# First expert's operands in product order, an early router half, and three closing steps tile by tile

## The chip, the cores and the metric

The program runs on one core of a Trainium2 chip. The metric is device time in microseconds (us), lower is better. The core's engines each run their own instruction list in order and meet only at semaphores: TensorE (PE, matrix products), VectorE (DVE), ScalarE (ACT), GpSimd (POOL, here also the issuer of the indirect DMAs) and SyncE (SP, which issues the other DMAs).

## What is computed

A gated cross-attention block and a gated mixture-of-experts block, over 16 rows of 256 tokens with 512 features:

```python
x = x + tanh(g_xattn[0]) * attention(layernorm(x), ctx, ctx, wq, wk, wv, wo, biases)   # 16 heads, causal
xt = layernorm(x).reshape(4096, 512)
scores = softmax(xt @ Wr)                       # 8 experts
G, idx = top_k(scores.T, 1024)                  # each expert takes its 1024 best tokens
h = gelu(xt[idx] @ W1[e] + b1[e])               # 512 -> 2048
X_e = h @ W2[e] + b2[e]                         # 2048 -> 512
x = x + tanh(g_ffn[0]) * scatter_add(G * X_e)
```

## The kernel before

Three phases follow each other: attention with the router (to 840 us of the profiled execution), the choice of tokens (to 884 us), and the experts (the rest). Every product of 32-bit numbers in the experts is made from a high and a low part: ACT copies a tile into a rounded `_hi` tile, DVE subtracts that from the original into a `_lo` tile, and PE adds up hi·hi, hi·lo and lo·hi. So each operand costs one ACT and one DVE instruction, and is complete only with its low part.

**Router.** The attention loop runs from -1 to `LAST` = 16. In its last step only the closing work of row 15 is left: the output projection by halves (O0, O1), layer norm by DVE, the transposes X2T0 and X2T1 of the two 128-token tiles (L781), each evacuated by ACT into `xn2T` (L473), and the logits R (L786): for each of two tiles, four products with `wr`. Each 32-bit matmul shows as two in the trace. Around these, `keep_running` (L794) puts products with no use. DVE's softmax, the store of the scores and the phase's barrier follow R.

**Choice of tokens.** A serial search by DVE, with a tiny product at each round, to 884 us. Then POOL gathers 1024 token rows, 128 to an indirect DMA.

**Expert, layer 1.** The hidden axis is cut into 16 blocks, taken by pairs (`PAIRS` = 8), and the 1024 tokens into two halves. Each pair's four block-by-half products are made by seven products in place of eight (Strassen's scheme): `PRODUCTS` names the seven, each with a weight operand (R11 to S4) and a token operand (B11, B21, B22 and the sums T1 to T4). A product is six matmuls of 512 columns at L1853. The token operands of an expert are made once, ahead of its first pair: `x_copy` (ACT, out of the transposes' banks into `xs`), `x_sum` (DVE, in place, T1 to T4), `x_high` (ACT) and `x_low` (DVE). One semaphore, `x_ready`, counts the low parts, so PE's wait for an operand is a wait for all that stand ahead of it on DVE. For expert 0 the order on DVE is B11, B21, sum T1, sum T3, B22, sum T2, sum T4, T1, T2, T3, T4; PE's second product wants T2.

DVE then prepares the weights of the second pair (`w1_sum` at L1607 to L1614, `w1_low` at L1623 to L1627, the last of which needs ACT's copy of the sums at L1393), and only then comes to `sum_of(n, 1)` (L1666), which combines the first product with the second. Of the seven, the first product is copied out of its bank by ACT (`keep_first`, L1418, `first_product`), which for pair 0 stands on ACT behind the weights of the second pair. PE waits for that copy ahead of product 3, for sum 1 ahead of product 4 (counted from 0), for sum 2 ahead of product 5.

**Expert, layer 2.** 32 steps, one for each hidden block and half; a step is 12 matmuls at L1863, three for each of four token tiles, into four banks. Its operands `h_hi`, `h_lo`, `w2_hi`, `w2_lo` lie in three slots (`RING` = 3): ACT refills the slot of step s once step s-3 is done (`slot_free`, `step_done`). The two last steps of an expert go tile by tile (`layer2_end`: step 30 and step 31 of tile 0, then of tile 1, and so on), so that tiles finish one after the other. A finished tile of the last expert goes through ACT (`y_scale`, L1445) and DVE (`y_add`, L1674) and is added to the output in DRAM by one indirect DMA of POOL (L1324).

Of the kernel before, what the change touches and what calls it, by code (L numbers as in the profile page):

```python
# [19 lines left out]
KB = D // P  # L20
TPB = SEQ // P
N = BATCH * SEQ
EXPERTS = 8
TOPK = max(4, -(-N * 2 // EXPERTS))
DI = 2048
HB = DI // P
# [126 lines left out]
def attention_phase(nc, a, out, rows_dram, ident, scores, tanh_g, psum, sb_all, sem):  # L153
    ctx = ExitStack()
    with ctx:
# [529 lines left out]
        def _(pe):  # L685
# [48 lines left out]
            def filling(what, part, i, p):  # L734
# [46 lines left out]
                        ins = pe.transpose(w[:, k * P:(k + 1) * P], rows[q][:, t, k * P:(k + 1) * P], ident[:])  # L781
                if what == "R":
                    wait_banks(pe, drained, i - 1, ("X2T0", "X2T1"), (1 - bank,))
                    for t in range(TPB):
                        for k in range(KB):
                            ins = pe.matmul(w[:, t * EXPERTS:(t + 1) * EXPERTS], xn2T[:, t, k, :], wr[:, k, :],  # L786
                                            start=(k == 0), stop=(k == KB - 1))
# [3 lines left out]
            def keep_running(fb, times):  # L791

                for n in range(times):
                    pe.matmul(O[fb % 2][:, 3 * P:4 * P], ident[:], ident[:], start=True, stop=True)  # L794

            halves_of = {}

# [17 lines left out]
            def step(i, p, h):  # L815

                halves_of["h"] = h if not p else h + 1
                for n in range(HEADS if "A" in stages(i) else 1):
                    if "A" in stages(i):
                        if n + 1 < HEADS:  # L820
                            scores_of(i, p, n + 1)
                        if i == 0 and n == 0:
                            pe.wait_ge(w_lo_done, 4 * KB)
                        turn(i, n)

                    if n > 0:
                        values_of(i, p, n - 1)
                    elif "U" in stages(i):
                        values_of(i - 1, 1 - p, HEADS - 1)
                    if n == HEADS - 1 and "P" in stages(i):  # L830
                        scores_of(i + 1, 1 - p, 0)
                    if n % HPB != 0 and i == BATCH - 1:
                        keep_running((n - 1) // HPB, 2)
                    for what, part in parts_at(i, n):
                        if i == LAST and what in ("O0", "X2T0", "X2T1", "R") and not part:
                            keep_running(KB - 1, 4)
                        if at_start(i) and what in ("K1", "V1") and not part:
                            turn_weights("wv" if what == "K1" else "wo")
                        if at_start(i) and what == "V0" and not part:
                            pe.wait_ge(w_lo_done, 3 * KB)  # L840
                        filling(what, part, i, p)
                if at_start(i):
                    scores_of(0, 0, 0)
# [334 lines left out]
R11, R12, R22, S1, S3, S2, S4 = range(7)  # L1178
B11, B21, B22, T1, T2, T3, T4 = range(7)
PRODUCTS = ((R11, B11), (S2, T2), (S1, T1), (R12, B21), (S3, T3), (R22, T4), (S4, B22))  # L1180
RING = 3


# [6 lines left out]
def expert_phase(nc, a, out, rows_dram, ident, tanh_g, raw1, raw2, w1_in, w2_in, index, b1, numbers, psum, sb_all,  # L1190
# [7 lines left out]
    with ctx:  # L1198
# [154 lines left out]
        def _(act):  # L1353
# [100 lines left out]
            for k in range(KB):  # L1454
                x_copy(0, 1, k)
            x_high(0, B22, 1, 1)
            x_high(0, T1, 0, 0)
            x_high(0, T2, 1, 1)
            x_high(0, T3, 0, 1)
# [4 lines left out]
            def first_half(e, f):  # L1464

                for p in range(PAIRS):
                    n = PAIRS * f + p
                    if p == 0 and e is not None:
                        y_scale(e, 1, 0)
                        y_scale(e, 1, 1)  # L1470
                    keep_first(n)
                    if p == 0 and e is not None:
                        y_scale(e, 1, 2)
                    if 0 < p < PAIRS - 1:
# [64 lines left out]
        def _(dve):  # L1539
# [164 lines left out]
            w1_low(0, 0, 1)  # L1704
            gates_of(0, 0)
            x_low(0, B11, 0, 0)
            x_low(0, B21, 1, 0)
            gates_of(0, 1)
            x_sum(0, T1)
            x_sum(0, T3)  # L1710
            x_low(0, B22, 1, 1)
            x_sum(0, T2)
            x_sum(0, T4)
            x_low(0, T1, 0, 0)
            x_low(0, T2, 1, 1)
            x_low(0, T3, 0, 1)
            x_low(0, T4, 1, 0)
            w1_sum(0, 1)
            w1_low(0, 1, 0)
# [90 lines left out]
        def _(pe):  # L1810
# [20 lines left out]
            def product(e, p, at):  # L1831
# [3 lines left out]
                if at == 0:  # L1835
                    pe.wait_ge(w1_ready, n + 1)
                if p == 0:
                    pe.wait_ge(x_ready, 7 * e + x + 1)
                if at < 3 and p == 0:
                    pe.wait_ge(y_scaled, 8 * e + STILES + at + 1)  # L1840
                elif at == 0:
# [47 lines left out]
                if STILES - 1 in tiles:  # L1889
                    ins.then_inc(step_done, 1)  # L1890

            def layer2_end(e, tiles):

                if 0 in tiles:
                    layer2_wait(e, STEPS - 2)
                    layer2_wait(e, STEPS - 1)
                for t in tiles:
                    for n in range(3):
                        ins = layer2(e, STEPS - 2, t, n)
                    if t == STILES - 1:  # L1900
                        ins.then_inc(step_done, 1)
                    for n in range(3):
                        ins = layer2(e, STEPS - 1, t, n)
                    ins.then_inc(y_full if t < STILES - 1 else step_done, 1)

            def place_tokens(e, n):
# [42 lines left out]
            def second_half(e, last):  # L1949

                for r in range(HB):
                    layer2_tiles(e, HB - 2 + r, (0, 1, 2, 3))
                    if not last and r in (4, 5):
                        turn_tokens(e + 1, 0, 2 * (r - 4))
                        turn_tokens(e + 1, 0, 2 * (r - 4) + 1)
                    if not last and r in (9, 10):
                        turn_tokens(e + 1, 1, 2 * (r - 9))
                        turn_tokens(e + 1, 1, 2 * (r - 9) + 1)
                if last:
                    layer2_end(e, (0, 1, 2, 3))  # L1960

            def expert(e, f):
                if e is not None:
# [23 lines left out]
```

## Time and profile before

| what | us |
|---|---|
| three runs: lowest, median, highest | 2279.57, 2279.85, 2283.48 |
| the profiled execution | 2283.31 |
| its span, first to last instruction | 2281.5 |
| PE busy (share of the span) | 2164.3 (95%) |
| DVE busy | 1409.8 (62%) |
| ACT busy | 1241.5 (54%) |
| POOL busy | 409.6 (18%) |

The mean granted PE clock is 0.975 of full speed. The four times lie at two places, about 2279.7 and 2283.4. Read the table as: PE is busy nearly everywhere; where it isn't, as in the choice of tokens, DVE runs a serial chain. Times in the following sections count from the span's start.

### The profile page before, as it was taken

To read this page: it belongs to the slowest core of one execution; us is meant where nothing else is said; L and a number is where in the kernel's file an instruction comes from. 1 tells how busy PE (TensorE), PEld (TensorE's weight loads), DVE (VectorE), ACT (ScalarE), POOL (GpSimd) and SP (SyncE) were. 2 spreads that over 40 slices of the span, in tenths; PEclk is the share of its full clock that TensorE was granted. 3 is DMA by queue.
4 is the path that set the end of the run, shared out by engine and by line. 5 is a ranking of instruction groups with operands and counts; after the bars stand their busy time and mean duration, and the time that the engine had idled before them with its cause. 6 is when DMAs were issued, how large, how long until landed. Compare 5 with 4: busy or idle time off the path is not lost. (4 is left out here: it accounts for less than half of the span.)

```text
span 2281.5 us, 37389 instructions
## 1 busy us (share of the span) xinstructions
PE 2164.3 (95%) x12327; PEld 1872.4 (82%) x12327; DVE 1409.8 (62%) x3395; ACT 1241.5 (54%) x2349; POOL 409.6 (18%) x375
## 2 busy tenths in 40 slices
PE   5999999999999962999999999999999999999997
PEld 5999999999999861788888888888888888888886
DVE  3455545555555457757757757757757757757654
ACT  3566666666666522546546546546546546546543
POOL 1222332222322121002102102102102102102102
PEclk9899999999999975999999999999999999999999
DMA  5345444454444311135335334335324334424414
GB/s 157 91 112 141 121 114 119 118 140 121 118 116 118 102 67 47 61 98 125 76 101 125 79 98 125 85 92 125 91 86 125 93 88 121 94 87 121 97 51 97
DMA packets 147728, 236.27 MB, mean 104 GB/s; under 512 B 21312, under 2 KB 54224, under 8 KB 147536
## 3 DMA queue, kind: packets, MB, share of 16 engines
q1 hardware_dynamic: 132880, 199.50, 30.1%
q0 software_dynamic: 14656, 34.37, 8.3%
q8 instruction: 100, 1.64, 0.3%
q14 instruction: 92, 0.75, 0.1%
HBM read 149.77 MB, written 33.69 MB: 80 GB/s over the span
## 5 line engine op out<-in xcount | busy, mean ns | idle before, releaser
L1863 PE MATMUL bank<-w_hi,h_hi 128*128 128x512 f32 x1024 | 401.8, 392 | 3.3 <-DVE w_lo L1634 3.3
L1863 PE MATMUL bank<-w_hi,h_lo 128*128 128x512 f32 x1024 | 398.9, 390 | 0.0
L1863 PE MATMUL bank<-w_lo,h_hi 128*128 128x512 f32 x1024 | 398.8, 389 | 0.0
L1853 PE MATMUL bank<-x_hi,w_hi 128*128 128x512 f32 x896 | 355.3, 397 | 12.4 <-DVE x_lo L1573 7.8
L1853 PE MATMUL bank<-x_hi,w_lo 128*128 128x512 f32 x896 | 350.2, 391 | 0.0
L1853 PE MATMUL bank<-x_lo,w_hi 128*128 128x512 f32 x896 | 349.8, 390 | 0.0
L523 DVE CUSTOM_DVE_ANT_0 E<-bank,mask 128x128 f32<-128x128 f32 (+1 forms) x512 | 162.2, 354 | 211.4 <-PE bank L695 209.1
L494 ACT ACTIVATE ET<-bank 128x384 f32<-128x384 f32 x256 | 124.2, 485 | 203.5 <-PE bank L704 203.3
L1863 PEld LDWEIGHTS bank<-w_hi,h_hi 128*128 128x128 f32 x1024 | 192.4, 188 | 44.8 <-DVE h_lo L1642 5.7
L1863 PEld LDWEIGHTS bank<-w_hi,h_lo 128*128 128x128 f32 x1024 | 192.3, 188 | 40.1
L1863 PEld LDWEIGHTS bank<-w_lo,h_hi 128*128 128x128 f32 x1024 | 192.4, 188 | 38.8
L1853 PEld LDWEIGHTS bank<-x_hi,w_hi 128*128 128x128 f32 x896 | 168.7, 188 | 54.4 <-DVE x_lo L1573 8.2
L1324 POOL DMA_INDIRECT out_x<-y,picks_out x64 | 113.1, 1767 | 536.1 <-DVE y L1674 505.0
L1853 PEld LDWEIGHTS bank<-x_hi,w_lo 128*128 128x128 f32 x896 | 168.7, 188 | 36.0
L1853 PEld LDWEIGHTS bank<-x_lo,w_hi 128*128 128x128 f32 x896 | 168.9, 189 | 33.6
L1634 DVE TENSOR_TENSOR w_lo<-w_raw,w_hi 128x512 fp32r<-128x512 f32 x256 | 175.5, 686 | 16.2 <-ACT w_hi L1400 15.8
L1400 ACT ACTIVATE w_hi<-w_raw 128x512 fp32r<-128x512 f32 x256 | 158.4, 619 | 9.0 <-DMA w_raw<-in_L_ffn_W 8.8
L1434 ACT ACTIVATE h_second<-h_second,b 128x512 f32<-128x512 f32 x128 | 92.6, 724 | 124.7 <-DVE h_second L1666 124.7
L704 PE MATMUL bank<-ident,E 128*128 128x128 f32 x768 | 130.4, 279 | 7.3 <-ACT E L431 5.3
L1411 ACT ACTIVATE h_hi<-h_second 128x512 fp32r<-128x512 f32 x128 | 80.9, 632 | 103.5 <-issue 83.7
L1642 DVE TENSOR_TENSOR h_lo<-h_second,h_hi 128x512 fp32r<-128x512 f32 x128 | 89.1, 696 | 76.8 <-ACT h_hi L1411 75.0
L430 ACT ACTIVATE E<-E,least 128x128 f32<-128x128 f32 x256 | 102.3, 400 | 51.2 <-DVE least L523 47.6
(238 smaller groups left out, 4638.6 us busy)
## 6 DMA issues: line engine op xcount, KB each, us to landing
w_raw<-in_L_ffn_W SPq DMA_DIRECT2D x256, 256.0 KB, 2.7
w_raw<-in_L_ffn_W SPq DMA_DIRECT2D x64, 512.0 KB, 5.0
K_stacked<-KT_hi SPq DMA_DIRECT2D x256, 64.0 KB, 2.5
Q_stacked<-QT_hi SPq DMA_DIRECT2D x256, 64.0 KB, 2.0
token_rows<-rows SPq DMA_DIRECT2D x16, 520.0 KB, 3.0
cin<-in_ctx SPq DMA_DIRECT2D x16, 512.0 KB, 4.9
xin<-in_x SPq DMA_DIRECT2D x16, 512.0 KB, 4.3
K_stacked<-KT_lo SPq DMA_DIRECT2D x128, 64.0 KB, 2.4
```

Source lines behind the costliest of these rows:

```text
L430: act.activation(E[e][:, 0:P], E[e][:, 0:P], ACT.Exp, bias=least[e][:, 0:1], scale=-1.0)
L494: act.activation(ET[n % 2][:], PT[n % 2][:, 0:3 * P], ACT.Copy).then_inc(et_done, 1)
L523: ins = dve.tensor_tensor_reduce(out=E[e][:, lo:hi], in0=S[e][:, lo:hi], in1=mask[:, (1 - t) * P:2 * P], scale=-SCALE, scalar=-MASKED, op0 ...
L704: ins = pe.transpose(PT[n % 2][:, k * P:(k + 1) * P], E[n % 2][:, k * P:(k + 1) * P], ident[:])
L1324: pool.indirect_dma_start(out=out_rows, out_offset=bass.IndirectOffsetOnAxis(ap=picks_out[th][:, t:t + 1], axis=0), in_=y[:, t, :], in_off ...
L1400: act.activation(w2_hi[s % RING][:], raw2[s % 2][:], ACT.Copy).then_inc(w2_hi_done, 1)
L1411: act.activation(h_hi[s % RING][:], src[:] if s < HB else src, ACT.Copy).then_inc(h_hi_done, 1)
L1434: act.activation(tile, tile, ACT.Gelu, bias=b1[:, bass.ds(e, 1), m]).then_inc(h_done, 1)
L1634: dve.tensor_tensor(w2_lo[s % RING][:], raw2[s % 2][:], w2_hi[s % RING][:].bitcast(F32), ALU.subtract).then_inc(w2_ready, 1)
L1642: dve.tensor_tensor(h_lo[s % RING][:], src, h_hi[s % RING][:].bitcast(F32), ALU.subtract).then_inc(h_ready, 1)
L1853: ins = pe.matmul(ACC[at][:, :], l[:, k, :], r[:, x, k, :], start=(at in OPEN and i == 0), stop=(i == 5), skip_group_check=True)
L1863: return pe.matmul((R, Q)[th][t][:, :], x[s % RING][:, cols], w[s % RING][:, :], start=(m == 0 and n == 0), stop=(m == HB - 1 and n == 2))
```

## The change

Three edits. First, expert 0: on DVE the low part of B21 moves behind that of T2, and sum T4 moves behind the low part of T3; PE's wait for a token operand of expert 0 counts by a new list (`READY_FIRST`); on ACT `keep_first(0)` moves ahead of the high parts of T1 to T4. Second, in the last attention step the four products of token tile 0's logits go ahead of the transposes X2T1. Third, the last three steps of the last expert, in place of two, go tile by tile; their waits all stand ahead of the first of them.

```diff
-                    for t in range(TPB):
+                    for t in range(1 if i == LAST else 0, TPB):
...
+            def first_logits(i):
+
+                bank, n = fill(i, "R")
+                pe.wait_ge(drained[bank], n - 1)
+                for k in range(KB):
+                    pe.matmul(W[bank][:, 0:EXPERTS], xn2T[:, 0, k, :], wr[:, k, :], start=(k == 0), stop=(k == KB - 1))
...
+                        if i == LAST and what == "X2T1":
+                            first_logits(i)
                         filling(what, part, i, p)
...
+READY_FIRST = (B11, B22, T1, T2, B21, T3, T4)
...
             x_high(0, B22, 1, 1)
+            keep_first(0)
             x_high(0, T1, 0, 0)
...
-                    keep_first(n)
+                    if n > 0:
+                        keep_first(n)
...
             x_low(0, B11, 0, 0)
-            x_low(0, B21, 1, 0)
             gates_of(0, 1)
             x_sum(0, T1)
             x_sum(0, T3)
             x_low(0, B22, 1, 1)
             x_sum(0, T2)
-            x_sum(0, T4)
             x_low(0, T1, 0, 0)
             x_low(0, T2, 1, 1)
+            x_low(0, B21, 1, 0)
             x_low(0, T3, 0, 1)
+            x_sum(0, T4)
             x_low(0, T4, 1, 0)
...
-                    pe.wait_ge(x_ready, 7 * e + x + 1)
+                    pe.wait_ge(x_ready, 7 * e + (READY_FIRST.index(x) if e == 0 else x) + 1)
...
-            def layer2_end(e, tiles):
+            def layer2_end(e, tiles, steps=2):
+                behind = [STEPS - steps + n for n in range(steps)]
                 if 0 in tiles:
-                    layer2_wait(e, STEPS - 2)
-                    layer2_wait(e, STEPS - 1)
+                    for s in behind:
+                        layer2_wait(e, s)
                 for t in tiles:
+                    for s in behind:
+                        for n in range(3):
+                            ins = layer2(e, s, t, n)
+                        if t == STILES - 1 and s < STEPS - 1:
+                            ins.then_inc(step_done, 1)
...
-                    layer2_tiles(e, HB - 2 + r, (0, 1, 2, 3))
+                    if not (last and r == HB - 1):
+                        layer2_tiles(e, HB - 2 + r, (0, 1, 2, 3))
...
-                    layer2_end(e, (0, 1, 2, 3))
+                    layer2_end(e, (0, 1, 2, 3), RING)
```

DVE at the head of the expert phase, before: `x_lo` is a low part, `xs` a sum, and the `w_sums` row begins the weights of the second pair; `h_second<-first_product,bank` is sum 1.

```order
L1573 TENSOR_TENSOR x_lo<-xs,x_hi 128x1024 x2
L1558 TENSOR_SCALAR gate_next<-h_second,tanh_g 128x4
L1595 TENSOR_TENSOR xs<-xs 128x2x512 x2
L1573 TENSOR_TENSOR x_lo<-xs,x_hi 128x1024
L1595 TENSOR_TENSOR xs<-xs 128x2x512 x2
L1573 TENSOR_TENSOR x_lo<-xs,x_hi 128x1024 x4
L1607 TENSOR_TENSOR w_sums<-w_raw 128x256
```

One low part more stood ahead, and the four last low parts followed the four sums.

The same place on DVE now (all line numbers are 12 higher).

```order
L1585 TENSOR_TENSOR x_lo<-xs,x_hi 128x1024
L1570 TENSOR_SCALAR gate_next<-h_second,tanh_g 128x4
L1607 TENSOR_TENSOR xs<-xs 128x2x512 x2
L1585 TENSOR_TENSOR x_lo<-xs,x_hi 128x1024
L1607 TENSOR_TENSOR xs<-xs 128x2x512
L1585 TENSOR_TENSOR x_lo<-xs,x_hi 128x1024 x4
L1607 TENSOR_TENSOR xs<-xs 128x2x512
L1585 TENSOR_TENSOR x_lo<-xs,x_hi 128x1024
L1619 TENSOR_TENSOR w_sums<-w_raw 128x256
```

The run of four is now B22's followers T1, T2, B21, T3; the fourth sum (T4) and its low part close the list, next to each other, ahead of the weights of the second pair.

PE at the end of the last expert, before, with slot and bank numbers (banks 0 to 3 are the token tiles; slots 2, 0 and 1 hold steps 29, 30 and 31).

```order
L1863 MATMUL bank3<-w2_hi1,h_lo1 128x512
L1863 MATMUL bank0<-w2_hi2,h_hi2 128x512 [waits w2_ready,h_ready]
L1863 MATMUL bank0<-w2_lo2,h_hi2 128x512
L1863 MATMUL bank0<-w2_hi2,h_lo2 128x512
L1863 MATMUL bank1<-w2_hi2,h_hi2 128x512
L1863 MATMUL bank1<-w2_lo2,h_hi2 128x512
L1863 MATMUL bank1<-w2_hi2,h_lo2 128x512
```

Step 29 waited for its own operands and ran over all four tiles; the wait for steps 30 and 31 stood twelve matmuls behind it.

The same place now.

```order
L1875 MATMUL bank3<-w2_hi1,h_lo1 128x512
L1875 MATMUL bank0<-w2_hi2,h_hi2 128x512 [waits w2_ready,h_ready]
L1875 MATMUL bank0<-w2_lo2,h_hi2 128x512
L1875 MATMUL bank0<-w2_hi2,h_lo2 128x512
L1875 MATMUL bank0<-w2_hi0,h_hi0 128x512
L1875 MATMUL bank0<-w2_lo0,h_hi0 128x512
L1875 MATMUL bank0<-w2_hi0,h_lo0 128x512
L1875 MATMUL bank0<-w2_hi1,h_hi1 128x512
```

The one wait, of the same two semaphores, stands ahead of step 29's first matmul and is now for the operands of step 31, in slot 1, which the instruction just above it still reads.

## Rows read from the trace of the kernel before

**Rows 1.** The page, busy time, share and instructions of PE.

```profile
PE 2164.3 (95%) x12327; PEld 1872.4 (82%) x12327; DVE 1409.8 (62%) x3395; ACT 1241.5 (54%) x2349; POOL 409.6 (18%) x375
```

**Rows 2.** Timeline, router's end: start us, us, engine, line, operation [idle before <-releaser].

```profile
832.01 0.60 ACT L473 ACTIVATE xn2T<-bank 128x512 f32<-128x512 f32 x1 [8.32 <-PE bank L781]
...
834.67 0.63 PE L781 MATMUL bank<-ident,rows 128*128 128x128 f32 x4 [1.86 <-DVE rows L601]
...
836.08 1.92 PE L786 MATMUL bank<-wr,xn2T 128*128 128x8 f32 x16
```

**Rows 3.** Timeline of PE, first pair of expert 0, products 1 to 5.

```profile
911.96 0.79 PE L1853 MATMUL bank<-x_hi,w_hi 128*128 128x512 f32 x1 [7.77 <-DVE x_lo L1573]
...
912.97 0.63 PE L1853 MATMUL bank<-x_hi,w_lo 128*128 128x512 f32 x1
...
915.53 0.63 PE L1853 MATMUL bank<-x_hi,w_lo 128*128 128x512 f32 x1
...
917.55 0.47 PE L1853 MATMUL bank<-x_hi,w_hi 128*128 128x512 f32 x1 [0.65 <-ACT first_product L1418]
...
919.04 0.47 PE L1853 MATMUL bank<-x_hi,w_hi 128*128 128x512 f32 x1
...
921.66 0.47 PE L1853 MATMUL bank<-x_hi,w_hi 128*128 128x512 f32 x1 [0.99 <-DVE h_second L1666]
```

**Rows 4.** Timeline of DVE over the same stretch.

```profile
901.24 2.36 DVE L1573 TENSOR_TENSOR x_lo<-xs,x_hi 128x1024 fp32r<-128x1024 f32 x2 [4.92 <-ACT x_hi L1376]
...
903.64 2.35 DVE L1595 TENSOR_TENSOR xs<-xs 128x1024 f32<-128x1024 f32 x2
...
907.05 2.58 DVE L1595 TENSOR_TENSOR xs<-xs 128x1024 f32<-128x1024 f32 x2
909.54 4.62 DVE L1573 TENSOR_TENSOR x_lo<-xs,x_hi 128x1024 fp32r<-128x1024 f32 x4
...
918.21 0.68 DVE L1666 TENSOR_TENSOR h_second<-first_product,bank 128x512 f32<-128x512 f32 x1
```

**Rows 5.** Timeline of ACT over the same stretch.

```profile
901.94 2.05 ACT L1365 ACTIVATE xs<-bank 128x512 f32<-128x512 f32 x4
...
908.39 2.95 ACT L1376 ACTIVATE x_hi<-xs 128x1024 fp32r<-128x1024 f32 x3 [2.28 <-DVE xs L1595]
...
916.83 0.58 ACT L1418 ACTIVATE first_product<-bank 128x512 f32<-128x512 f32 x1
```

**Rows 6.** Stretches: length, busy of PE, PEld, DVE, ACT, POOL, then PEclk.

```profile
36.20:40.00 3.80, 3.77 (x32) 3.80 (x33) 0.00 (x0) 0.58 (x2) 0.00 (x0) 1.00 0.37 93
...
56.00:59.40 3.40, 3.40 (x19) 3.40 (x17) 0.69 (x1) 1.66 (x4) 3.40 (x2) 0.50 0.41 103
```

**Rows 7.** Timeline of PE, where those two idle stretches end.

```profile
36.23 0.36 PE L731 MATMUL bank<-xnT_hi,wq_hi 128*128 128x256 f32 x1 [2.57 <-DVE xnT_lo L563]
...
55.60 0.53 PE L704 MATMUL bank<-ident,E 128*128 128x128 f32 x3 [2.78 <-ACT E L431]
```

**Rows 8.** Timeline of PE, the last 36 matmuls: the first and the last.

```profile
2259.59 0.39 PE L1863 MATMUL bank<-w_hi,h_hi 128*128 128x512 f32 x1
...
2267.53 0.39 PE L1863 MATMUL bank<-w_hi,h_lo 128*128 128x512 f32 x1
```

**Rows 9.** Timeline of DVE at the end.

```profile
2261.26 0.68 DVE L1634 TENSOR_TENSOR w_lo<-w_raw,w_hi 128x512 fp32r<-128x512 f32 x1
2264.80 0.75 DVE L1674 SCALAR_TENSOR_TENSOR y<-b,gate,y 128x512 f32<-128x512 f32 x1 [2.86 <-issue]
...
2268.89 0.75 DVE L1674 SCALAR_TENSOR_TENSOR y<-b,gate,y 128x512 f32<-128x512 f32 x1 [0.33 <-ACT y L1445]
```

**Rows 10.** Timeline of POOL at the end: the first and the last of four scatters.

```profile
2266.35 2.01 POOL L1324 DMA_INDIRECT out_x<-y,picks_out  x1 [22.44 <-DVE y L1674]
...
2272.36 1.54 POOL L1324 DMA_INDIRECT out_x<-y,picks_out  x1 [0.30 <-issue]
```

**Rows 11.** Stretch behind the last scatter's issue, the last two columns DMA share and GB/s.

```profile
2274.00:2275.00 1.00, 0.00 (x0) 0.00 (x0) 0.00 (x0) 0.00 (x0) 0.00 (x0) 0.50 1.03 164
```

More of the change, by code:

```diff
@@ L1890, in layer2_tiles @@
                     ins.then_inc(step_done, 1)
-            def layer2_end(e, tiles):
+            def layer2_end(e, tiles, steps=2):
+                behind = [STEPS - steps + n for n in range(steps)]
                 if 0 in tiles:
-                    layer2_wait(e, STEPS - 2)
-                    layer2_wait(e, STEPS - 1)
+                    for s in behind:
+                        layer2_wait(e, s)
                 for t in tiles:
[L1898 to L1903, printed above, removed]
+                    for s in behind:
[3 more added lines that the diff above has]
+                            ins.then_inc(step_done, 1)
                     ins.then_inc(y_full if t < STILES - 1 else step_done, 1)
```

## The prediction

> **What bounds the kernel now.** I began with the page's shares: PE is busy for 95% of the span [rows 1], so a gain must come out of a place where PE waits. The change touches three of these, and I read the timeline of each engine there. At the router's end PE stands in a serial chain: transposes X2T1 at 834.67, eight logit matmuls at 836.08 for 1.92 us, then DVE [rows 2]. At the head of the experts PE waits 7.77 us for a low part of DVE, then shortly for ACT's `first_product` at 917.55, then 0.99 us for sum 2 at 921.66 [rows 3]. The reader is to see one thing more in that stretch: DVE hardly rests from 901.24 to sum 1 at 918.21 [rows 4]. Its rows stand end to end (one instruction of 1024 columns every 1.14 us), and product 4 at 919.04 [rows 3] starts 0.15 us after sum 1's end, 918.21 + 0.68 = 918.89. So two chains meet at product 4: PE's own, and DVE's. At the end of the program PE runs 36 matmuls without a gap, 2259.59 to 2267.53, 0.227 us apart [rows 8], and behind them stand four scatters on POOL, from 2266.35 to 2272.36 + 1.54 = 2273.90 [rows 10], and DMA engines that are full behind that [rows 11].
>
> **Router's first half early.** Four of eight matmuls leave the end: half of 16 records in 1.92 us, minus the overlap of the last with its own tail, 8 x 0.116 = 0.93 us [rows 2]. Where they go, they wait for ACT's `xn2T`, 832.01 + 0.60 = 832.61, and take about 0.95 us, to 833.7. The transposes they stand ahead of come at 834.67, after an idle PE of 1.86 us [rows 2], so nothing of them shows; if that cover were gone they would cost what they save. No DMA is moved, and on other engines nothing. What follows (softmax on DVE, the scores' store, the barrier, the serial search on DVE) all hangs on this result, so the step gives **-0.93 us**.
>
> **Head of the experts, product 1.** I walk DVE's new order with the old durations: 1.14 us from start to start, 1.22 us to the end, 0.15 us from an ACT end to a DVE start or the reverse. Low B11 starts at 901.24 as before. Sum T1 is now next but for the small gate, and it wants the second of ACT's four copies, 901.94 + 0.48 + 0.60 = 903.0 (four in 2.05 us, [rows 5]): it starts at 903.14, not 903.64 [rows 4]. Sum T3 follows at 904.28. Low B22 at 905.42 wants ACT's high part, which stands right behind the copies that end at 901.94 + 2.05 = 903.99 [rows 5], so it is there at 905.2. Sum T2 is at 906.55, done at 907.78. Low T1 is at 907.69. ACT makes the high part of T2 from 907.9 to 908.96 (one of three in 2.95 us, [rows 5]), so low T2 starts at 909.11, ends at 910.34, and product 1 starts at 910.39, against 911.96 [rows 3]: 1.57 us earlier. ACT's `keep_first(0)` fits between the high parts of B22 and T1: 0.5 us from 905.1, for a bank that was ready at 911.96 - 7.77 = 904.19 [rows 3], and the high part of T1 is done at 906.6, still before DVE asks at 907.69. Product 3 then no longer waits for the copy of 916.83 [rows 5], at which PE stood some 0.8 us. Taken alone, PE's chain gains 1.6 + 0.8 = 2.4 us.
>
> **Head of the experts, product 4.** The other chain goes the other way. After low T2: low B21 at 910.25, low T3 at 911.39, sum T4 at 912.53, done at 913.75. Now the last low part needs ACT's high part of T4, which cannot start before the sum: 913.87 to 914.93. So low T4 starts at 915.08, where DVE was free at 913.67: an empty 1.41 us that was covered before by three low parts. It ends at 916.31. Before, the four low parts ended at 909.54 + 4.62 = 914.16 and sum 1 followed 4.05 us later, at 918.21 [rows 4], past the second pair's weights, whose order, and whose own round trip to ACT, the change leaves alone. So sum 1 comes at 920.36: the waits for the copy (0.63 us), for T2 (0.28 us) and for T4 (1.41 us), less 0.2 us that sum T4 waited for sum T2 before. Product 4 starts at 920.36 + 0.68 + 0.15 = 921.2, **2.13 us later** than at 919.04 [rows 3]. What is queued behind the wait on DVE is the second pair's weights and sums 1 to 5; who waits for sum 1 is PE. Nothing on ACT or SP is earlier for it. From product 4 on PE's work is the same, and with PE busy 95% of the time [rows 1] no later gap is large enough to take 2 us back; the earlier products 1 to 3 only lengthen the wait ahead of product 4.
>
> **The clock there.** PE's granted clock has two levels, 2.4 and 1.2 GHz. After the 7.77 us wait the matmuls came (915.53 - 912.97) / 6 = 0.427 us apart [rows 3], against 0.227 us at the end [rows 8], for at least the 3.6 us from 911.96 to 915.53. Products 1 to 3 are 18 matmuls: nine at the low pace and nine at the high one, 910.39 to 916.4; all at the low pace, to 918.1. PE is idle from there to 921.2, for 3.1 to 4.8 us. A wait of 2.78 us was followed by the low clock (0.50 over 56.0 to 59.4), one of 2.57 us was not (1.00 over 36.2 to 40.0) [rows 6, 7]. The new wait is longer than both, so I take the low clock: product 4's six matmuls cost 6 x (0.427 - 0.23) = 1.2 us more, and sum 2, for which PE waits again, hangs on them. Bounds: 0 if the clock holds, 1.8 us if nine matmuls run slow. The head sums to 2.13 + 1.18 = **+3.3 us** (2.1 to 3.9).
>
> **Three steps tile by tile.** The edit removes nothing; it reorders 36 matmuls. Its wait is now for step 31's operands ahead of step 29. These cannot be early: ACT fills step 31's slot once step 28 is done, at 2259.6, and the last of the operands, `w_lo`, ends at 2261.26 + 0.68 = 2261.94 [rows 9]. Before, steps 30 and 31 began at 2259.59 + 12 x 0.227 = 2262.31 [rows 8] and step 29 covered this. Now PE stands from 2259.6 to 2262.0, 2.4 us. Tile 0 is complete after 9 matmuls of 36 where it was after 18, 17 x 0.227 = 3.86 us after the first start became 2.4 + 0.1 + 8 x 0.227 = 4.3 us: 0.45 us later; the other tiles by 1.1, 1.8 and 2.5 us. The four scatters stand on POOL, started by the first `y`: 2264.80 + 0.75 = 2265.55, then 0.8 us to 2266.35 [rows 9, 10]. The last `y` was ready at 2268.89 + 0.75 = 2269.64 [rows 9] and its scatter came at 2272.36 [rows 10], so POOL's row of issues has 1.9 us to hide the last tile's 2.5 us. First scatter 0.45 us later, last one max(2272.36 + 0.46, 2269.64 + 2.5 + 0.8) = 2272.9: **+0.5 us**. The DMA engines are full behind it (share 1.03, [rows 11]), so the landing moves by the first scatter's 0.45 at least.
>
> **Sum.** -0.93 + 3.3 + 0.5 = +2.9 us. The profiled execution took 2283.31 us, its span 2281.5, so the same execution would give 2286.2; the median of the runs is 2279.85, 3.5 us under it, and gives **2282.8 us**.
>
> **Rivals.** (a) The tail's wait also takes the clock down. 2.4 us lies a little under the wait of 2.57 us that left it alone and not far from that of 2.78 us that didn't [rows 6, 7]. If it falls at once, tile 0's nine matmuls take 9 x 0.2 = 1.8 us more, the first scatter and with it the last move by 2.26 us in place of 0.5: -0.93 + 3.3 + 2.26 = +4.6 us, 2284.5 us, slower by just over 0.2%. It decides if the low clock comes before tile 0 is done; if it comes later, less. The Trainium skill (TensorE: Matmul & The Clock Gate, Part 1) says that the clock goes back to half rate only after the watcher has seen a whole stretch of no work, which a short wait between dense matmuls would not give; by that rule this rival is worth nothing and the time stays at 2282.8 us. The rows with 2.57 and 2.78 us are on both sides, so I keep it at 22%.
> (b) The clock holds at the head as well: +1.7 us, 2281.6 us. For it speaks the 2.57 us wait, which was not followed by the low clock [rows 6, 7]; against it that the new wait is longer by 0.5 us at the least.
> (c) DVE's empty stretches are made up (ACT's T4 part overlaps, or sum 1 isn't what product 4 waits for): product 4 stays at 919.04, -0.93 + 0 + 0.5 = -0.4 us, 2279.4 us. Against it: DVE works strictly in its listed order, and 918.89 + 0.15 = 919.04 is exact.
> (d) The change does what it sets out to do at the head: PE's own chain sets product 4, -0.93 - 2.4 + 0.5 = -2.8 us, 2277.0 us. It would need sum 1 at 916.5 on an engine that had no idle time to give before.
> (e) Both clocks fall for longer, or the lower place of the runs (3.6 us apart) isn't met again: over +4.6 us.
>
> **How the numbers follow.** Forecast 0.52, (a) 0.22, (b) 0.11, (c) 0.07, (d) 0.03, (e) 0.05. A measurement of this kernel can tell about 0.2%, 4.6 us, from no change. No case reaches -4.6 us; (a) ends at the bound, and I count four fifths of it as slower: slower 0.18 + 0.05 = 0.23, faster 0.03 for what I don't see, same 0.74. The range must hold the forecast, (a), (b), and the 3.6 us between the two places of the runs: 2280.3 to 2287.0 us.
>
> **What would show it.** Right: in the new profile, product 1 near 909.5 (all times 0.93 earlier), no wait ahead of product 3, a wait of 3 to 5 us ahead of product 4 released by `h_second` of DVE, an idle DVE of about 1.4 us ahead of the last low part, granted clock 0.5 at product 4; R's row half as long; PE idle for 2.4 us ahead of the last 36 matmuls, released by `w_lo`, and the last scatter about 0.5 us later against PE's step 28. Wrong: no DVE idle time before sum 1, or product 4 following product 3 directly (then c or d); a clock of 1.00 at product 4 (b); a clock of 0.5 in the last 5 us of PE (a).

## The result, and the profile after

| | before | after |
|---|---|---|
| median of eight runs each, taken side by side | 2282.3 us | 2289.65 us |
| lowest and highest of them | 2279.57 to 2286.93 us | 2283.71 to 2296.66 us |
| profiled execution, and its span | 2283.31 us, 2281.5 us | 2284.90 us, 2283.1 us |

The changed kernel takes 1.0029 of the time [1.0016 to 1.0041]: slower by 0.3%, and its median is outside the range that was given. The ratio, with its 95% interval in brackets, is an estimate from all runs and not the quotient of the two medians, which is 1.0032; the verdicts go by the interval. The profiled execution is 1.6 us longer, much less than the 7.35 us between the medians, so one trace can't explain the whole, and several were needed.

The page's row of busy time answers [rows 1]: nothing moved that a share could show.

```profile
PE 2165.2 (95%) x12327; PEld 1872.1 (82%) x12327; DVE 1409.4 (62%) x3395; ACT 1242.5 (54%) x2349; POOL 407.5 (18%) x375
```

**Router**, timeline of after, against [rows 2] (start us, us, engine, line, operation, idle before and its releaser):

```profile
830.18 0.60 ACT L473 ACTIVATE xn2T<-bank 128x512 f32<-128x512 f32 x1 [8.32 <-PE bank L781]
830.83 1.06 PE L801 MATMUL bank<-wr,xn2T 128*128 128x8 f32 x8
832.84 0.63 PE L781 MATMUL bank<-ident,rows 128*128 128x128 f32 x4 [0.95 <-DVE rows L601]
834.25 1.03 PE L786 MATMUL bank<-wr,xn2T 128*128 128x8 f32 x8
```

Eight of the sixteen matmuls now stand in PE's old wait for `rows`, which shrank from 1.86 us to 0.95, and the eight at the end take 1.03 us where sixteen took 1.92. From the start of X2T1 to DVE's maximum it is 2.47 us where it was 3.37: 0.90 us less.

**Head, PE.** Timeline of after, products 1 to 5 and the first layer 2 matmul, against [rows 3]:

```profile
907.48 0.79 PE L1865 MATMUL bank<-x_hi,w_hi 128*128 128x512 f32 x1 [6.23 <-DVE x_lo L1585]
...
911.86 0.39 PE L1865 MATMUL bank<-x_hi,w_hi 128*128 128x512 f32 x1
...
918.25 0.76 PE L1865 MATMUL bank<-x_hi,w_hi 128*128 128x512 f32 x1 [4.87 <-DVE h_second L1678]
918.81 0.63 PE L1865 MATMUL bank<-x_lo,w_hi 128*128 128x512 f32 x1
...
922.13 0.47 PE L1865 MATMUL bank<-x_hi,w_hi 128*128 128x512 f32 x1 [0.99 <-DVE h_second L1678]
...
931.77 0.39 PE L1875 MATMUL bank<-w_hi,h_hi 128*128 128x512 f32 x1
```

**Head, DVE and ACT.** The same stretch, against [rows 4, 5]:

```profile
898.29 1.23 DVE L1585 TENSOR_TENSOR x_lo<-xs,x_hi 128x1024 fp32r<-128x1024 f32 x1 [5.08 <-ACT x_hi L1386]
...
902.12 0.58 ACT L1428 ACTIVATE first_product<-bank 128x512 f32<-128x512 f32 x1
...
910.95 1.06 ACT L1386 ACTIVATE x_hi<-xs 128x1024 fp32r<-128x1024 f32 x1 [3.95 <-DVE xs L1607]
912.15 1.23 DVE L1585 TENSOR_TENSOR x_lo<-xs,x_hi 128x1024 fp32r<-128x1024 f32 x1 [1.32 <-ACT x_hi L1386]
...
917.42 0.68 DVE L1678 TENSOR_TENSOR h_second<-first_product,bank 128x512 f32<-128x512 f32 x1
```

The whole head stands some 3 us earlier in this execution, so I read it from its own start, that of low B11 on DVE (901.24 before, 898.29 after). From there product 1 comes after 9.19 us (before 10.72), the first copy is made long before product 3 wants it, and the last low part waits 1.32 us for ACT. Product 4 comes after 19.96 us; before it was 17.80. PE stands 4.87 us in front of it, for sum 1.

**The clock there.** Two stretches of after (length, busy time of PE, PEld, DVE, ACT, POOL, then PE's granted clock, DMA share, GB/s):

```profile
917.70:921.00 3.30, 2.75 (x6) 1.82 (x6) 0.40 (x1) 0.04 (x1) 0.00 (x0) 0.50 0.00 0
921.10:927.00 5.90, 4.91 (x22) 4.05 (x22) 4.49 (x8) 2.84 (x5) 0.00 (x0) 1.00 0.17 44
```

Product 4's six matmuls run at 1.2 GHz. In this execution it is those six alone. From the head's start to the first layer 2 matmul it is 33.48 us, against 30.06 before: +3.42 us.

**Tail.** Timeline of after, against [rows 8 to 10]: step 28's last matmul, the first and last of the 36, the operand waited for, and the first and last scatter.

```profile
2260.64 0.39 PE L1875 MATMUL bank<-w_hi,h_lo 128*128 128x512 f32 x1
2262.52 0.68 DVE L1646 TENSOR_TENSOR w_lo<-w_raw,w_hi 128x512 fp32r<-128x512 f32 x1
2263.35 0.47 PE L1875 MATMUL bank<-w_hi,h_hi 128*128 128x512 f32 x1 [2.33 <-DVE w_lo L1646]
...
2268.19 1.57 POOL L1334 DMA_INDIRECT out_x<-y,picks_out  x1 [23.09 <-DVE y L1686]
...
2271.41 0.39 PE L1875 MATMUL bank<-w_hi,h_lo 128*128 128x512 f32 x1
...
2274.41 1.54 POOL L1334 DMA_INDIRECT out_x<-y,picks_out  x1 [0.30 <-issue]
```

Before, step 28 ended with the matmul one pace ahead of [rows 8], at 2259.37. From there the first scatter was at 6.98 and is at 7.55 us, the last was at 12.99 and is at 13.77, the end of the span was at 22.12 and is at 22.44.

**The account of this execution.** Head's start 2.95 us earlier (0.90 of it the router's, the rest isn't the change's, as will be seen), head +3.42, the 1328 us between the first layer 2 matmul and step 28 +0.80, tail +0.32: +1.6 us, the difference of the spans.

### The profile page after: what moved, and what is told of

It is laid out like the page before. It is cut to its first block and busy times, and to the rows that moved or that the text cites. A ratio compares the mean times of both kernels' runs of the same rounds, so it can differ in the third digit from the quotient of the medians.

```text
span 2283.1 us, 37389 instructions
## 1 busy us (share of the span) xinstructions
PE 2165.2 (95%) x12327; PEld 1872.1 (82%) x12327; DVE 1409.4 (62%) x3395; ACT 1242.5 (54%) x2349; POOL 407.5 (18%) x375
```

## The experiments

Each kernel was compared with the kernel before on the same chip. I read each of their traces by the same three anchors: low B11's start, the first layer 2 matmul, step 28's last matmul. "Head" is the time between the first two.

**The change again, twice** (no edit to the changed kernel).

> The changed kernel itself, beside its three edits alone. Theory M (the three local terms are all there is: router -0.93, head +3.3, tail +0.5 us): +2.9 us against the kernel before, +4.6 if PE's clock falls at the tail. Theory N (one edit carries some 4 us more that the profiled execution did not show): +6 to +9 us again. Theory C (the wide scatter of the first comparison): the difference comes back nearer to +3 us.

> The changed kernel on the same chip as the one above, for a third trace of it. Low clock behind product 4 for 10.2 us again (35.8 us from low B11 to layer 2), or for 3.4 us (33.5 us); time +5 to +7 us by the first two comparisons.

Measured: 1.0026 [1.0014 to 1.0039] and 1.0014 [1.0001 to 1.0028], medians 5.1 and 5.2 us over before's. The slowdown is real: three intervals of three lie above 1. The estimates are smaller than in the first comparison, and the plain mean of the three ratios is 1.0023, or 5.2 us. So the +3 us of Theory C was not met, nor clearly the +6 to +9 us of Theory N. The head takes 35.82 and 34.82 us, not 33.48. The third trace was expected to have the low clock for 10.2 or for 3.4 us and has it for 6.8. Stretches of the first of these two traces:

```profile
913.40:916.60 3.20, 1.06 (x5) 0.55 (x3) 2.67 (x7) 1.74 (x3) 0.00 (x0) 1.00 0.00 0
916.80:926.80 10.00, 7.78 (x18) 5.67 (x19) 4.36 (x7) 2.34 (x5) 0.00 (x0) 0.50 0.09 26
927.00:930.00 3.00, 3.00 (x14) 2.48 (x14) 2.59 (x6) 2.58 (x6) 0.00 (x0) 1.00 0.01 3
```

And its PE, products 4 and 5:

```profile
918.03 0.77 PE L1865 MATMUL bank<-x_hi,w_hi 128*128 128x512 f32 x1 [3.57 <-DVE h_second L1678]
...
921.92 0.77 PE L1865 MATMUL bank<-x_hi,w_hi 128*128 128x512 f32 x1 [0.99 <-DVE h_second L1678]
922.48 0.63 PE L1865 MATMUL bank<-x_lo,w_hi 128*128 128x512 f32 x1
...
933.91 0.39 PE L1875 MATMUL bank<-w_hi,h_hi 128*128 128x512 f32 x1
```

Here the low clock lasts 10 us: it begins in the wait ahead of product 4 and takes in product 4, the 0.99 us wait for sum 2, and products 5 and 6, 18 matmuls. At 0.2 us more for each that is 3.6 us, the excess of this trace's head over the 2.14 us by which product 4 is late. Product 4 starts 19.94 us after the head's start, as in the first trace; all the rest of the difference is clock.

**One edit at a time.** The router's part:

```
                 if what == "R":
-                    for t in range(TPB):
+                    for t in range(1 if i == LAST else 0, TPB):
...
+                        if i == LAST and what == "X2T1":
+                            first_logits(i)
```

> Only the four logit products of token tile 0 go ahead of X2T1. Theory M: R's row is half as long, -0.9 us from X2T1's start to the barrier, 2281.4 where the kernel before has 2282.3, the same by measurement. Theory N with the router as its place: slower by 3 us or more, although the row at R is shorter.

Measured 0.9999 [0.9987 to 1.001], and 2.47 us from X2T1's start to the maximum: the 0.9 us are there, and too small for a time of the whole kernel.

The head's part (copy, DVE's order and `READY_FIRST`):

```
             x_high(0, B22, 1, 1)
+            keep_first(0)
...
             x_low(0, B11, 0, 0)
-            x_low(0, B21, 1, 0)
...
             x_sum(0, T2)
-            x_sum(0, T4)
...
             x_low(0, T2, 1, 1)
+            x_low(0, B21, 1, 0)
             x_low(0, T3, 0, 1)
+            x_sum(0, T4)
             x_low(0, T4, 1, 0)
```

> Only expert 0's operand order and the early copy of its first product. Theory M: product 4 starts 2.1 us later against low B11, product 5 3.3 to 3.4 us later, total +3.3 us (2.1 to 3.9 by the clock). Theory N with the head as its place: +6 us or more, with matmuls at the low pace over more than one stretch behind product 4.

Measured 1.0021 [1.0011 to 1.0031]: this part carries the slowdown. Its PE, product 4 and the first layer 2 matmul, with low B11 at 899.69:

```profile
919.63 0.77 PE L1856 MATMUL bank<-x_hi,w_hi 128*128 128x512 f32 x1 [5.06 <-DVE h_second L1669]
...
935.62 0.39 PE L1866 MATMUL bank<-w_hi,h_hi 128*128 128x512 f32 x1
```

Head 35.93 us, product 4 at 19.94, low clock for 10.2 us. The +3.3 us of Theory M was too little; the low pace over more than one product is what Theory N had described.

The tail's part:

```
-                    layer2_end(e, (0, 1, 2, 3))
+                    layer2_end(e, (0, 1, 2, 3), RING)
```

> Only the last three steps tile by tile. Theory M: PE waits 2.3 us ahead of them, the last scatter 0.8 us later against step 28, total +0.5 us. Rival a: PE's clock falls in the last 36 matmuls, total +2.3 us. Theory N with the tail as its place: +4 us or more.

> The tail's edit alone a second time, for another trace and more runs. Theory M: the last scatter 0.8 us later against step 28's last matmul (13.8 us in place of 13.0), PE's clock high to the end, time +0.5 us. Rival a: in some executions the clock falls in the last 36 matmuls, and their time, 8.06 us from first to last start, becomes 9 to 10 us; the median then is +2 us or more, as the first +2.6 us.

Measured 1.0014 [1.0002 to 1.0026] and 1.0005 [0.9994 to 1.0017]: no more than 0.1%, and one comparison alone would not have said so. The first trace has the scatters where the changed kernel has them (7.56 and 13.78 us behind step 28). The second has not; its stretches and its PE:

```profile
2263.80:2266.10 2.30, 0.07 (x1) 0.00 (x0) 1.29 (x2) 1.15 (x2) 0.00 (x0) 1.00 0.00 0
...
2267.50:2270.80 3.30, 3.30 (x9) 2.62 (x8) 0.47 (x1) 0.69 (x1) 0.00 (x0) 0.50 0.00 0
```

```profile
2263.48 0.39 PE L1863 MATMUL bank<-w_hi,h_lo 128*128 128x512 f32 x1
2266.19 0.47 PE L1863 MATMUL bank<-w_hi,h_hi 128*128 128x512 f32 x1 [2.33 <-DVE w_lo L1634]
...
2275.83 0.39 PE L1863 MATMUL bank<-w_hi,h_lo 128*128 128x512 f32 x1
```

The wait is the same 2.33 us, the clock falls 1.2 us after it has ended, and the 36 matmuls take 9.64 us where they took 8.06. The scatters are at 8.41 and 15.34 us. This is rival (a), in one trace of two.

**The head's part split in two.** The copy alone moved ahead; and DVE's order alone:

```
             x_high(0, B22, 1, 1)
+            keep_first(0)
```

> Head: only the early copy of the first product, DVE's order as before. Theory M: product 3 starts without its wait, 0.8 us earlier, and product 4 where it was, 17.8 us behind low B11, held by sum 1: 30.05 us, time unchanged. Rival (PE's own chain): 29.2 us, time 0.8 us shorter.

> Head: only the order of the low parts, the first product's copy stays behind the second pair's weights on ACT. From low B11's start to the first matmul of layer 2 it was 30.05 us before and 33.5 or 35.8 us in the changed kernel. Theory M (DVE's chain to sum 1 sets product 4, the copy is no part of the loss): product 1 is 1.6 us earlier, sum 1 is again 2.1 us later; the copy now comes at 17.8 us behind low B11 and product 3 waits for it, so product 4 is about 21 us behind low B11 (20.0 with the early copy): 34 to 36 us. Rival (PE's own chain sets the time): 28.5 us.

Copy alone: 0.9996 [0.9985 to 1.0007], head 30.01 us. Its product 4, with low B11 at 902.57, is at 17.80 us as before, and now has a wait for sum 1 ahead of it:

```profile
920.37 0.47 PE L1855 MATMUL bank<-x_hi,w_hi 128*128 128x512 f32 x1 [0.74 <-DVE h_second L1668]
```

The copy was never what set product 4. Order alone: 1.0021 [1.0005 to 1.0038], head 33.62, a little under the 34 to 36 us expected; product 4 is at 20.94, as expected. PE waits at product 3 instead, and is back at the full pace at 922.90:

```profile
919.18 0.55 PE L1854 MATMUL bank<-x_hi,w_hi 128*128 128x512 f32 x1 [3.79 <-ACT first_product L1419]
...
922.90 0.39 PE L1854 MATMUL bank<-x_hi,w_hi 128*128 128x512 f32 x1
```

The copy stands in its old place there, behind the high part of T4, and that is what the new order makes late. So the copy's move only matters once the order is made, and then changes the place of the wait. Behind that wait products 3 and 4 ran without a hole, and the low clock lasted 3.4 us.

**The clock held up.** Sixteen small matmuls into a bank not in use, between products 3 and 4, so that PE isn't idle ahead of product 4; once on the head's part alone, once on the whole change:

```
                     product(f, p, 3)
+                    if e is None and p == 0:
+                        stay_busy(16)
                     product(f, p, 4)
```

> The changed head, and 16 matmuls of no use (32-bit identity, 128 columns, into an unused bank) between products 3 and 4. Theory M with the clock as the second half of the loss: product 4 stays 20.0 us behind low B11, but its six matmuls run 0.23 us apart, and the first matmul of layer 2 comes 32.2 us behind low B11, +2.1 us against before where the changed head gave +3.4 and +5.8. Rival (the low clock is not what the rest hangs on): 33.5 to 35.8 us as without them.

> The changed kernel with 16 matmuls of no use (32-bit identity, 128 columns) between products 3 and 4 of expert 0, pair 0. If the low clock behind product 4 is the term that was too small: 32.2 us from low B11's start to the first matmul of layer 2 (33.5 and 35.8 without them), and time +1.7 us against the kernel before (router -0.9, head +2.1, tail +0.5), up to +3.3 with a fallen clock at the tail, where the changed kernel has +5 to +7. If the excess is elsewhere: +4 us or more still.

Measured 1.0006 [0.9992 to 1.0021] and 1.001 [1.0 to 1.0019]. PE of the first (each matmul stands there as two records, so 32):

```profile
914.57 3.73 PE L1928 MATMUL bank<-ident 128*128 128x128 f32 x32
918.25 0.47 PE L1856 MATMUL bank<-x_hi,w_hi 128*128 128x512 f32 x1
...
920.87 0.47 PE L1856 MATMUL bank<-x_hi,w_hi 128*128 128x512 f32 x1 [0.99 <-DVE h_second L1669]
...
930.51 0.39 PE L1866 MATMUL bank<-w_hi,h_hi 128*128 128x512 f32 x1
```

Low B11 started at 898.31, so product 4 is at 19.94 us as without them, product 5 at 22.56 instead of 23.83, layer 2 at 32.20. That is +2.14 us, the later sum 1 and nothing else; 3.7 us of the trace without them (35.93) were clock. The added work is free there and gives the 3.7 us back, without a cure for the 2.14. In the second kernel the head took 32.62 us: DVE waited twice, for 0.4 us more in all, for ACT's copies of the tokens, sum 1 came that much later, and product 4 at 20.36. Its time is 2.3 us over before's by the ratio, between the +1.7 and the +3.3 us expected; its interval reaches +4 us, so here the trace decides and not the time. Its tail was one with the low clock:

```profile
2262.60:2265.80 3.20, 3.20 (x9) 2.50 (x8) 0.00 (x0) 0.00 (x0) 0.00 (x0) 0.50 0.00 0
```

The same on the tail, eight such matmuls ahead of the last 36:

> The tail's edit with 8 matmuls of no use (32-bit identity, 128 columns, into a bank of the other half) in PE's 2.3 us wait. Theory M: the same as the edit alone, last scatter 13.8 us behind step 28's last matmul, +0.5 us. Rival a: the fallen clock was the larger part of the tail's +2.6 us; time back to +0.5 us while the edit alone stays at +2 us or more.

Measured 0.9994 [0.9983 to 1.0005]. The clock stayed high, with scatters at 7.55 and 13.77 us. Four traces of six with the edit and without such matmuls had that too, so one trace can't show that the matmuls did it.

**The head mended.** If the loss is the round trip for T4, it must go when the sum of T4 stands one low part earlier, and sum 1 ahead of what the second pair wants:

```
             x_low(0, B21, 1, 0)
-            x_low(0, T3, 0, 1)
             x_sum(0, T4)
+            x_low(0, T3, 0, 1)
+            sum_of(0, 1, 0)
             x_low(0, T4, 1, 0)
             w1_sum(0, 1)
             w1_low(0, 1, 0)
-            w1_low(0, 1, 1)
...
-                    sum_of(n, 1, p)
+                    if n > 0:
+                        sum_of(n, 1, p)
...
                     sum_of(n, 3, p)
+                    if n == 0:
+                        w1_low(0, 1, 1)
```

> The changed head with two things more on DVE: sum T4 goes ahead of the low part of T3, so that ACT's high part of T4 is made under it, and sum 1 goes ahead of the second pair's weights, the last of which move behind sum 3. Theory M: product 4 no longer waits for DVE; it starts 15.2 us behind low B11 where it was 17.8, the first matmul of layer 2 comes 27 to 28 us behind low B11, time 2 to 3 us under the kernel before. Rival (some other wait takes over, such as the second pair's weights at the next product): 29 us or more.

Measured 0.9993 [0.9983 to 1.0002], an interval that still holds 1. Product 4 is at 16.10 us, 1.7 us earlier than before and 3.8 earlier than with the change, though not at the 15.2 us expected. Sum 1 and two places of PE:

```profile
912.03 0.68 DVE L1669 TENSOR_TENSOR h_second<-first_product,bank 128x512 f32<-128x512 f32 x1
...
918.22 0.47 PE L1859 MATMUL bank<-x_hi,w_hi 128*128 128x512 f32 x1 [0.99 <-DVE h_second L1669]
...
927.13 0.50 PE L1859 MATMUL bank<-x_hi,w_hi 128*128 128x512 f32 x1 [0.33 <-DVE h_second L1669]
928.62 0.39 PE L1869 MATMUL bank<-w_hi,h_hi 128*128 128x512 f32 x1
```

No low clock at product 4. Of the 1.7 us 1.0 reach layer 2 (29.03 us); the second row of PE is the new wait, for sum 1 of the second pair, which now stands behind deferred work on DVE. So it is the rival that was met, another wait that takes over (29 us or more), and not the 27 to 28 us of Theory M.

**The tail mended, and all of it.** The tail starts with tile 0 and 1 of steps 29 and 30, whose operands are there, and waits for each step only where it is first used:

```
+                for s, tiles in ((STEPS - 3, (0,)), (STEPS - 2, (0,)), (STEPS - 3, (1,)), (STEPS - 2, (1,)),
+                                 (STEPS - 1, (0,)), (STEPS - 1, (1,)), (STEPS - 3, (2,)), (STEPS - 2, (2,)),
...
+                    if 0 in tiles:
+                        layer2_wait(e, s)
```

> The last three steps by tiles, but step 31 is asked for only after steps 29 and 30 of tiles 0 and 1 (12 matmuls, 2.7 us, as much as its operands need). Theory M (the wait for step 31's operands is what the edit costs): no wait on PE, tile 0 complete after 15 matmuls and not 18, first scatter 6.3 us behind step 28's last matmul where it was 7.0, last one 12.3 where it was 13.0, time -0.7 us. Rival (the order by tiles itself costs, or DMA sets the end): last scatter earlier, end of the span not.

Measured 1.0003 [0.9991 to 1.0015]. In the trace the wait is gone and the scatters are at 6.30 and 12.08 us, 0.7 and 0.9 us earlier than before. As for a gain in time the run is inconclusive: 0.04% can't be told here.

The last kernel has the router's part, the mended head (with sum 1 of the second pair also moved ahead) and the mended tail.

> The router's edit, the mended head (sum T4 ahead of the low part of T3, sum 1 ahead of the second pair's weights, and also of the third pair's for pair 1) and the mended tail. Theory M: -0.9 - 1.8 - 0.7 = -3.4 us against the kernel before, 28.2 us from low B11's start to the first matmul of layer 2 where it was 30.05. Rival (a further wait takes over in pair 1): 29.0 us there, and -2.6 us in all.

Measured 0.9988 [0.9977 to 0.9999], median 2278.04 us against 2282.06. The head takes 28.38 us, the scatters are at 6.31 and 12.09:

```profile
917.48 0.47 PE L1870 MATMUL bank<-x_hi,w_hi 128*128 128x512 f32 x1 [0.99 <-DVE h_second L1678]
...
927.27 0.39 PE L1880 MATMUL bank<-w_hi,h_hi 128*128 128x512 f32 x1
```

Against the kernel before it is faster by 0.1%, with an interval that just leaves 1 out; the head is near the 28.2 us expected, and the ratio stands for 2.7 us of the 3.4 expected. It did not run beside the changed kernel, whose three ratios are all above 1.

## Why the prediction missed

The tally by the anchors, all from traces of their own. Under "low clock" stands how long PE's clock was at 1.2 GHz around product 4.

| kernel | product 4 | layer 2 | low clock | ratio of times |
|---|---|---|---|---|
| before | 17.80 | 30.06 | none | 1 |
| changed | 19.96 | 33.48 | 3.4 us | 1.0029 |
| changed, second | 19.94 | 35.82 | 10.2 us | 1.0026 |
| changed, third | 19.95 | 34.82 | 6.8 us | 1.0014 |
| head's part alone | 19.94 | 35.93 | 10.2 us | 1.0021 |
| the same, clock kept | 19.94 | 32.20 | none | 1.0006 |
| head mended | 16.10 | 29.03 | none | 0.9993 |
| all mended | 16.08 | 28.38 | none | 0.9988 |

**Router: right.** -0.93 us was forecast, -0.90 was seen; nothing showed where the four pairs of logit matmuls went.

**Head, product 1 and the copy: right.** Forecast 1.57 us earlier for product 1, seen 1.53 (10.72 to 9.19). Product 3 no longer waits for the copy.

**Head, product 4: right, and it is the change's fault.** Forecast 2.13 us later, seen 2.14 to 2.16 in four traces. The idle DVE ahead of the last low part is 1.32 us (forecast 1.41), released by ACT's high part of T4. Holding the clock up left just this: +2.14 us in the head. Moving the sum of T4 and sum 1 took it away. That DVE's chain to sum 1 makes product 4 late is shown. These two moves were made together, so the share of the round trip for T4 rests on the row with 1.32 us of idle DVE and not on a run of its own.

**The clock there: the step of the change that failed.** Under "The clock there" the text counted "product 4's six matmuls cost 6 x (0.427 - 0.23) = 1.2 us more", with "1.8 us if nine matmuls run slow" as the upper bound. That is the cost of one product. The clock does come down, as it said, but it came back after 3.4, 6.8, 10.2 and 10.2 us in the four traces. The head's extra over 2.14 us is 1.3, 2.6, 3.6 and 3.7 us: 2.8 on average, at most 3.7, where 1.2 and at most 1.8 stood. The first trace alone would have called the 1.2 right. The text's own bound came from the nine slow matmuls of [rows 3], which belong to PE's first run after 7.77 us, a run without a hole in it. Behind product 4 there is a hole, 0.99 us for sum 2, and no second one before layer 2. In the three long cases it lies inside the low stretch, in the short one behind it. Where the matmuls behind the wait ran on without a hole (the order alone, and the two tails with the low clock), the low clock lasted 3.4 us each time. That the hole prolongs it fits all seven traces but is argued from the rows; no run took the 0.99 us away alone. The head's term was +3.3 us (2.1 to 3.9) and measured +3.4 to +5.9, mean 5.0.

**Tail: right, with rival (a) beside it.** The wait was forecast at 2.4 us and is 2.33; the last scatter came 0.78 us later (forecast 0.5). In two of six traces with this edit the clock fell as well. Their last scatters are at 15.34 and 15.38 us in place of 12.99, +2.4 us, where (a) had 2.26; the end of the span, at 23.42 and 23.56, moves by 1.7. Over the six the end of the span is 22.57 us behind step 28 on average, against 21.80 in the seven traces that have the tail of before: +0.8 us. The Trainium skill (TensorE: Matmul & The Clock Gate, Part 1) says that the clock falls back only after a whole stretch without work. These two traces speak against it as a safe rule: there the clock fell behind a wait of 2.33 us between dense matmuls, and the measurement decides. Giving (a) 22% as an alternative for one run was the wrong form: it is a share of the executions, and its mean belonged in the sum.

**The base: low by 2.45 us.** The working started from the median of three, 2279.85 us; with five runs more it is 2282.3. It saw two places in four times and took the lower one. There are no two places: the eight runs spread over 7.4 us, and the 118 runs of the later comparisons lie between 2275.83 and 2291.52 with a median of 2282.3. With this base the same sum gives 2285.2 us. In the miss of the median this term is larger than that of the clock.

**What is left.** With the measured sizes the sum is -0.9 + 5.0 + 0.8 = +4.9 us, 0.21%. All three intervals of the changed kernel hold this; so do those of the single parts with their own sums (head alone +5.9 us in its trace, 0.26% in 0.11 to 0.31%; order alone +3.6 us, 0.16% in 0.05 to 0.38%). The first comparison's 7.35 us is 2.4 us over the sum, and its interval, 3.7 to 9.4 us, holds the sum, so chance among eight runs could be all of this. Each run's mean granted clock says where to look: 0.9719 over those eight runs, 0.975 and 0.9745 in the two repeats. The kernel before shows what this goes with. Of its 118 runs the 12 with a mean clock of 0.976 took 2280.5 us on average, the 9 with 0.972 took 2283.8: 0.83 us for each 0.001 (0.89 by a straight line through all 118). So 0.0028 less than in the repeats goes with 2.3 us. Where in those runs the clock was low, and why more often than in the repeats, no trace of theirs shows: it stays open. The other traces show that it need not be at a place of the change, nor behind a wait. In the second trace of the tail's edit, which has the lowest mean clock of the sixteen (0.971), it is low from 294.5 to 301.3 us, in attention:

```profile
291.40 1.95 PE L786 MATMUL bank<-wr,xn2T 128*128 128x8 f32 x16
...
292.00:294.00 2.00, 2.00 (x17) 1.87 (x17) 0.69 (x1) 1.13 (x4) 0.65 (x1) 1.00 0.03 8
295.00:300.00 5.00, 5.00 (x20) 4.42 (x18) 1.50 (x11) 1.40 (x4) 0.04 (x1) 0.50 0.00 0
```

PE was busy throughout; the clock fell about 3 us after the start of sixteen matmuls of 8 columns. The kernel before, in its trace, has a clock of 1.00 there (295 to 300 us). The miss of 6.85 us is then 2.45 us of the base, 1.7 of the head's clock, 0.3 of the tail and 2.4 left over, which go with a lower clock of unknown place or are chance.

## What to carry to other kernels

When an order is changed so that one consumer gets its operands sooner, follow the producer that comes last: here a sum placed next to the low part that hangs on it laid bare a round trip between two engines, and the engine that had no idle time to give passed it on. A wait that takes TensorE's clock down costs more than its own length, and the amount is to be priced as a spread over executions, from the shortest case to the one in which the low stretch runs on over a hole in the work behind it. Effects of one or two microseconds in 2,280 are to be read in the trace, from an anchor just ahead of the place, and not in the time.

## What the runs showed of the hardware

- **The same program, the same waits, another clock.** With product 4 at 19.94 to 19.96 us in four traces the low clock behind it lasted 3.4, 6.8 or 10.2 us, and the head took between 33.48 and 35.93 us.
- **A wait of 2.33 us ahead of 36 dense matmuls** was followed by the low clock in two of six traces, for 3.4 us each time: from 0.3 us after the first of them in one, from 1.2 us after it in the other. In the traces without this wait the clock stayed high over the last 36 matmuls.
- **The clock also falls without a wait.** In two of the sixteen traces it went to 0.50 in the middle of attention (at 294.5 us in one, at 627 us in the other) with PE at work and no wait marked in the 10 us ahead of it, both times about 3 us after the start of the sixteen 8-column matmuls of R; at the same places the trace of the kernel before has 1.00.
- **Work without a use held the clock at the head**: with 3.73 us of small matmuls in the wait product 4 ran at the full pace, and started no later for them, since PE waited there anyway.
- **The start of the head moves by itself.** Low B11 starts between 896.27 and 903.41 us over all sixteen traces, and 1328.0 to 1330.1 us pass from the first layer 2 matmul to step 28; the edits move the first by 0.9 us. This spread is as large as all that the change does, and explains how a profiled execution can be 1.6 us over before's while the medians are 5 to 7 us apart.
